# Transposes of the next quad of pair rows, placed between a quad's up and down products

## The chip, the cores and the metric
The kernel runs on one core of a Trainium2 chip. The metric is the device time of one execution in microseconds (us), the median of several runs. The core has a matrix engine (TensorE, PE), a vector engine (VectorE, DVE), a scalar engine (ScalarE, ACT), a general engine (GpSimd, POOL) and a queue engine (SyncE, SP) that issues most DMA transfers. Each engine takes its instructions in the order in which they are written and waits on semaphores for the others. TensorE writes to PSUM, which has eight banks of 128 x 512 float32.

## The reference, cut to what matters
The block is an adaptive layer norm block over x of shape 4 x 512 x 256: a Mamba2-like mixer, then a mixture of experts with two of eight experts per token.

```python
h = _layernorm(x) * (1 + ca) + sa
x = x + ga * _L0_attn_ref(h, ...)          # projection, conv, silu, chunked scan, out_proj
h = _layernorm(x) * (1 + cb) + sb
x = x + gb * _L0_ffn_ref(h, ...)
# in _L0_ffn_ref:
logits = jnp.tanh(xt @ Wg1.T) @ Wg2.T
_, top_idx = jax.lax.top_k(logits, 2)
up = jnp.einsum('td,ehd->teh', xt, Wup) + bup
h = jax.nn.silu(up)
down = jnp.einsum('teh,eoh->teo', h, Wdown) + bdown
out = jnp.einsum('te,teo->to', scores, down)
```

## The kernel before, in words
The four batch rows of 512 tokens go through the mixer one after the other, each in four tiles of 128 tokens. The mixer's steps of a tile are "tr" (transposes of x and products of keys and queries), "bt" (transposes of the keys), "z" and "out" (gating and output projection of the tile before), "state", "norm" and "y".

Rows 0 to 2 use the experts sparsely. GpSimd scatters each token's normed row to the two slots of its experts in DRAM (pair_rows). Tiles of 128 slots, each with one expert, then go through that expert: 23 tiles in a first group (rows 0 and 1), 15 in a second (row 2), four tiles to a quad, so quads 0 to 5 and 6 to 9; quads 5 and 9 have three tiles. A quad has three kinds of steps:
- "gt": TensorE transposes the quad's rows (L1748, two for each tile), ScalarE copies the two halves from PSUM (L1162, two copies).
- "gu" twice, for two tiles each: the up product (L1757, two matmuls for each tile), then silu on ScalarE (L1171, one for each tile).
- "gd" twice: the down product (L1766), a copy on ScalarE (L1182) and a store to pair_out (L1184).

Row 3 uses all experts densely at the end ("hid" L1617, "gate1" L1868, "gate2" L1876, "score", "spread" L1885 and L1894, then "up" L1902, "bc" L1909, "down" L1920). "comb" steps gather each sparse token's two results and add them (POOL L1056, DVE L1579 to L1584).

SyncE loads rows and weights of the pairs (function pairs). The rows of a quad (L841) go to a ring of eight tiles, the weights of a tile (L851, up and down weights together, 256 KB) to a ring of six tiles. So the weights for half a quad are requested when the down product three halves earlier is done (the second half of quad q after the first "gd" of quad q-1), and the rows of quad q+2 once "gt" of quad q is done. Its queue is in order, by quads: rows of quad q+2, weights of the second half of quad q+1, weights of the first half of quad q+2. The whole up and down weights of row 3 (1 MB each, L880 and L882) stand in the same queue, after those of the first half of quad 6 and of quad 7.

The order of all steps is one list, made by program_order. Each engine walks this list and issues its own part of every step. The pair steps are a list of their own (pair_steps, L150), from which program_order takes one at a time: each letter G in the table GAPS takes the next one into a place between the mixer's steps of row 3, and after the mixer they are taken in small batches. Which bank a step uses is fixed by its kind (bank_jobs). During the mixer "gt" uses banks 0 and 1, the first "gu" and "gd" of a quad bank 7, the second bank 2. Bank 7 is also that of "plan" and "bias", bank 2 that of "tr" and "bt". After it "gt" alternates between banks 0, 1 and 3, 4, while "gu" and "gd" use 5 and 6. A step waits until the step that used its bank before has been read.

```python
            for s in part("gt", q, g) + part("gu", q - 1, g) + part("gd", q - 1, g)]
```

Of the kernel before, what the change touches and what calls it, by code (L numbers as in the profile page):

```python
# [95 lines left out]
def program_order():  # L96

    def proj(b, *tiles):
# [8 lines left out]
             ("rows",), *proj(0, 8), *proj(0, 9), *proj(0, 10), *proj(0, 11),  # L107
             *proj(0, z_tiles[2]), ("d_dt", 0), *proj(0, z_tiles[3])]
    pair_work = pair_steps()
    for slot in range(BATCH):  # L110

# [38 lines left out]
def pair_steps():  # L150

    def part(kind, q, group):
        if not FIRST_QUAD[group] <= q < FIRST_QUAD[group] + GROUP_QUADS[group]:
            return []
        return [(kind, q)] if kind == "gt" else [(kind, q, h) for h in range(2)]

    return [s for g in range(2) for q in range(FIRST_QUAD[g], FIRST_QUAD[g] + GROUP_QUADS[g] + 1)
            for s in part("gt", q, g) + part("gu", q - 1, g) + part("gd", q - 1, g)]


def take(steps, count=1):
# [1871 lines left out]
```

How the kernel before makes its waits and increments, by code:

```python
        def wait_bank(eng, job):  # L529
            eng.wait_ge(full[bank_of[job]], use_no[job] + 1)
# [94 lines left out]
        def wait_bank_free(pe, job):  # L625
            if job in before:
                pe.wait_ge(*when_read[before[job]])
# [16 lines left out]
        def general_pe(pe, b, i):  # L644
            n = tile_no(b, i)
            p0, a0, d0 = (g_before(e, n) for e in ("pe", "act", "dve"))
            tok = slice(i * P, (i + 1) * P)
            pe.wait_ge(*when_read[g_after[b, i]])
            for j in range(CT_):
                ins = pe.transpose(g_bank[:, j * P:(j + 1) * P], conv[:, b % 2, j, tok], ident)
            ins.then_inc(g_pe, 1)
            p, a, d = p0 + G_PRE["pe"], a0 + G_PRE["act"], d0 + G_PRE["dve"]
            with pe.Fori(0, LEVELS) as lv:
                pe.wait_ge(g_dve, d + lv * G_LEVEL["dve"])
                pe.wait_ge(g_table, 16 * ((LEVELS + 1) * n + 1) + 16 * lv)
                for w in range(2):
                    ins = pe.matmul(g_bank[:, w * N_HEAD:(w + 1) * N_HEAD], g_tab[:, w, :], dt[:, n, :],
                                    start=True, stop=True)
                ins.then_inc(g_pe, 1)
                pe.wait_ge(g_act, a + 1 + lv * G_LEVEL["act"])
                for par in range(2):
                    if par:
                        pe.wait_ge(g_dve, d + 4 + lv * G_LEVEL["dve"])
# [16 lines left out]
                                start=True, stop=True)  # L680
            ins.then_inc(g_pe, 1)
            pe.wait_ge(g_act, a + 3)
            pe.wait_ge(g_dve, d + 1)
```

## Time and profile before
| | us |
|---|---|
| median of three runs | 456.32 |
| lowest and highest run | 452.03, 462.3 |
| the profiled execution | 454.92 |
| span from its first to its last instruction | 452.7 |
| mean granted clock of TensorE in it | 0.928 of full |

The page gives for each engine the busy time; TensorE's is far the largest share. The timeline gives each stretch of like instructions with its start, its duration and the idle time before it. The arrow names what ended that idle time. Line numbers are those of the kernel file.

### The profile page before, as it was taken

How to read it: one execution, taken by the hardware profiler on the slowest of the kernel's cores; microseconds unless marked ns; L12 is line 12 of the kernel's file. 1: busy time of each engine (PE TensorE's matmuls, PEld its weight loads, DVE VectorE, ACT ScalarE, POOL GpSimd, SP SyncE). 2: the span in 40 equal slices, each digit the busy share in tenths (PEclk: the TensorE clock that was granted, in tenths of full speed). 3: DMA queues.
4: the chain of work that ended last, by engine and by line, in shares of the span. 5: the costliest groups of instructions: out<-in, count | busy, mean ns of one | idle time of the engine just before them, and what ended most of it. 6: DMA issues, size and time to landing. Idle time of an engine off the chain costs nothing.

```text
span 452.7 us, 8779 instructions
## 1 busy us (share of the span) xinstructions
PE 391.1 (86%) x3224; PEld 251.9 (56%) x3224; DVE 289.5 (64%) x624; ACT 166.6 (37%) x291; POOL 138.3 (31%) x170
## 2 busy tenths in 40 slices
PE   7699798888878999798999799776988887988997
PEld 4388342465535556465655465442876776575365
DVE  4733748898894678997658999643643731035566
ACT  1516656542332252342343334022442334354310
POOL 1300200423224243047361208604246100516330
PEclk9859799999988999898999999967998999689999
DMA  8999911200000111002022001106466479997223
GB/s 264 366 385 387 369 66 36 49 13 4 1 2 2 50 25 60 1 2 94 3 72 61 0 3 55 42 2 192 138 196 225 143 236 308 307 301 256 82 70 116
DMA packets 45820, 56.41 MB, mean 125 GB/s; under 512 B 4228, under 2 KB 37676, under 8 KB 45764
## 3 DMA queue, kind: packets, MB, share of 16 engines
q1 hardware_dynamic: 38276, 44.38, 30.0%
q0 software_dynamic: 2304, 6.29, 4.2%
q10 hardware_dynamic: 5184, 4.98, 3.1%
q8 instruction: 36, 0.59, 0.5%
q14 instruction: 20, 0.16, 0.1%
HBM read 32.82 MB, written 22.82 MB: 123 GB/s over the span
## 4 chain that ended last, share of the span: by engine, by line
PE 53%; DVE 27%; issue 7%; DMA 5%; ACT 4%; SPq 2%; POOL 1%; DVEq 0%; ACTq 0%; POOLq 0%
DVE conv L1313 13%; PE ps L1701 13%; PE ps L1757 4%; PE ps L1766 3%; PE ps L1902 3%; PE ps L1920 3%; PE ps L1857 3%; PE ps L1831 3%; PE ps L1780 2%; PE ps L1627 2%; PE ps L1661 2%; DMA hs<-w_pair 2%; PE ps L1818 2%; PE ps L1800 2%; PE ps L1748 2%
## 5 line engine op out<-in xcount | busy, mean ns | idle before, releaser
L1701 PE MATMUL ps<-hT,win 128*128 128x512 f32 x256 | 134.4, 653 | 7.9 <-DVE conv L1313 6.8
L1313 DVE SCALAR_TENSOR_TENSOR conv<-ps,small,conv 128x511 f32<-128x511 f32 x144 | 106.6, 746 | 31.2 <-ACT conv L1141 27.8
L1701 PEld LDWEIGHTS ps<-hT,win 128*128 128x128 f32 x256 | 48.2, 205 | 52.3 <-issue 38.5
L1141 ACT ACTIVATE conv<-ps,small 128x512 f32<-128x512 f32 x48 | 37.2, 775 | 78.1 <-PE ps L1701 78.1
L945 POOL TENSOR_SCALAR rst<-mv 128x1 f32<-128x1 f32 x16 | 3.6, 228 | 133.8 <-DVE mv L1263 133.8
L1070 ACT ACTIVATE conv<-conv 128x512 f32<-128x512 f32 x48 | 29.8, 624 | 29.0 <-DVE conv L1313 29.0
L1056 POOL DMA_INDIRECT conv<-pair_out,ysloti x24 | 24.2, 1008 | 38.9 <-DVE x L1584 25.2
L1857 PE MATMUL ps<-wog,yT 128*128 128x256 f32 x128 | 32.1, 395 | 1.6 <-issue 1.6
L1857 PEld LDWEIGHTS ps<-wog,yT 128*128 128x128 f32 x128 | 24.9, 200 | 11.0 <-issue 8.2
L1627 PE MATMUL ps<-cst,conv 128*128 128x128 f32 x128 | 20.0, 278 | 9.3 <-issue 2.6
L1627 PEld LDWEIGHTS ps<-cst,conv 128*128 128x128 f32 x128 | 14.5, 141 | 21.9 <-issue 14.4
L1037 POOL DMA_INDIRECT pair_rows<-hs,sloti x24 | 24.1, 1006 | 6.9 <-issue 6.9
L1011 POOL TENSOR_TENSOR xv<-xtok,fv 128x512 f32<-128x512 f32 x16 | 17.9, 1116 | 27.2 <-ACT xtok L1197 27.1
L1757 PE MATMUL ps<-conv,hs 128*128 128x128 f32 x152 | 21.7, 290 | 4.9 <-DMA hs<-w_pair 3.9
L1800 PEld LDWEIGHTS ps<-xv,btok 64*64 64x64 f32 x448 | 13.5, 146 | 20.4 <-issue 13.6
L1800 PE MATMUL ps<-xv,btok 64*64 64x64 f32 x448 | 15.7, 237 | 9.4 <-ACT btok L1204 3.4
L1757 PEld LDWEIGHTS ps<-conv,hs 128*128 128x128 f32 x152 | 19.5, 200 | 7.2 <-issue 4.4
L1146 ACT ACTIVATE sz<-ps,small 128x512 f32<-128x512 f32 x16 | 10.9, 684 | 32.9 <-PE ps L1701 20.8
L1766 PE MATMUL ps<-hs,conv 128*128 128x256 f32 x76 | 21.1, 417 | 0.9 <-DVE hT L1570 0.8
L1831 PE MATMUL ps<-xv,gm 64*64 64x64 f32 x512 | 19.2, 227 | 2.2 <-PE ps L1818 0.9
L1831 PEld LDWEIGHTS ps<-xv,gm 64*64 64x64 f32 x512 | 16.9, 140 | 4.5 <-PE ps L1818 4.5
L1171 ACT ACTIVATE conv<-ps,bupt 128x128 f32<-128x128 f32 x38 | 11.9, 364 | 20.3 <-PE ps L1757 20.3
(189 smaller groups left out, 619.0 us busy)
## 6 DMA issues: line engine op xcount, KB each, us to landing
pair_rows<-zrow SPq DMA_DIRECT2D x1, 12288.0 KB, 43.8
hs<-w_pair SPq DMA_DIRECT2D x38, 256.0 KB, 4.1
conv<-pair_rows SPq DMA_DIRECT2D x38, 128.0 KB, 2.6
pair_out<-conv ACTq DMA_DIRECT2D x18, 256.0 KB, 4.6
conv<-x SPq DMA_DIRECT2D x4, 512.0 KB, 7.5
wog<-w_out_T SPq DMA_DIRECT2D x4, 512.0 KB, 3.9
win<-w_in_T SPq DMA_DIRECT2D x2, 512.0 KB, 7.8
hs<-w_mod SPq DMA_DIRECT2D x1, 1024.0 KB, 9.7
```

The source lines that it names most:

```text
L1037: pool.indirect_dma_start(xs_d, bass.IndirectOffsetOnAxis(routed(sloti, b, k, i), 0), hb[b][:, i, :], None, bounds_check=N_SLOT - 1, oob_i ...
L1056: pool.indirect_dma_start(yg[:, n % 4, k, :], None, ys_d[g], bass.IndirectOffsetOnAxis(routed(ysloti, b, k, i), 0), bounds_check=GROUP_TIL ...
L1070: act.activation(dst, dst, ACT.Silu).then_inc(silu_done, 1)
L1141: act.activation(conv[:, b % 2, m, :], bank(step), ACT.Identity, bias=cb[:, m:m + 1], scale=cw[:, m, KSIZE - 1:KSIZE]).then_inc(tap0, 1)
L1313: dve.scalar_tensor_tensor(out=dst, in0=bank(("proj", b, m))[:, 0:SEQ - s], scalar=cw[:, m, KSIZE - 1 - s:KSIZE - s], in1=dst, op0=ALU.mul ...
L1627: ins = pe.transpose(bank(job)[:, tile_cols(j)], conv[:, b % 2, base + j, tile_cols(i)], ident)
L1701: ins = pe.matmul(bank(step), win[:, k, m * P:(m + 1) * P], hT[:, k, b * SEQ:(b + 1) * SEQ], start=(k == 0), stop=(k == KD - 1))
L1757: ins = pe.matmul(bank(step)[:, tile_cols(t % 2)], wt[:, t % W_RING, k * P:(k + 1) * P], hg[:, q % 2, k, tile_cols(t % QUAD)], start=(k == ...
L1766: ins = pe.matmul(bank(step)[:, j * DM:(j + 1) * DM], hq[:, q % 2, tile_cols(t % QUAD)], wt[:, t % W_RING, KD * D_EXP:], start=True, stop= ...
L1800: ins = pe.matmul(ps[64 * par:64 * par + 64, bank_of[job], j * CHUNK:(j + 1) * CHUNK], btok[rows, n % 2, g * 64:(g + 1) * 64], xv[rows, n ...
L1831: last = pe.matmul(ps[rows, bank_of[job], j * CHUNK:(j + 1) * CHUNK], gm[rows, n % 2, par, j * CHUNK:(j + 1) * CHUNK], xv[rows, n % 2, g * ...
L1857: ins = pe.matmul(bank(step)[:, 0:DM], yT[:, n % 2, m, :], wog[:, m, :], start=(m == 0), stop=(m == CT_ - 1))
```

## The change
In the list of pair steps each round q held the transposes of quad q, then the up products of quad q-1, then the down products of quad q-1. Now the up products of quad q-1 come first, then the transposes of quad q, then the down products. Within a group the first "gt" and the last "gu" and "gd" have no partner and stay as they were. The number of steps in the list is the same, so each place that takes one from it gets another step at the same place.

```diff
@@ -155,7 +155,7 @@
         return [(kind, q)] if kind == "gt" else [(kind, q, h) for h in range(2)]
 
     return [s for g in range(2) for q in range(FIRST_QUAD[g], FIRST_QUAD[g] + GROUP_QUADS[g] + 1)
-            for s in part("gt", q, g) + part("gu", q - 1, g) + part("gd", q - 1, g)]
+            for s in part("gu", q - 1, g) + part("gt", q, g) + part("gd", q - 1, g)]
```

TensorE and ScalarE get another order; SyncE, GpSimd and VectorE keep theirs. Two places on TensorE follow. In the names L1748 is "gt", L1757 "gu", L1766 "gd".

The first is in the mixer, from the "bias" and "out" of tile 1 of row 3 to its "y" (L1729 is "plan", L1818 and L1831 "y"). Before:

```order
L1737 MATMUL ps<-bdg,sT 128x256 x2
L1857 MATMUL ps<-wog,yT 128x256 x4
L1748 MATMUL ps<-cst,conv 128x128 x8
L1757 MATMUL ps<-conv,hs 128x128 x4
L1729 MATMUL ps<-macc,onesb 128x8
L1818 MATMUL ps<-st,conv 64x64 x16
L1831 MATMUL ps<-xv,gm 64x64 x16
```

Now:

```order
L1737 MATMUL ps<-bdg,sT 128x256 x2
L1857 MATMUL ps<-wog,yT 128x256 x4
L1757 MATMUL ps<-conv,hs 128x128 x8
L1729 MATMUL ps<-macc,onesb 128x8
L1818 MATMUL ps<-st,conv 64x64 x16
L1831 MATMUL ps<-xv,gm 64x64 x16
```

The transposes of quad 3 left the place in front; both up products of quad 2 stand there together, and the transposes follow behind "y".

The second is after the mixer, from the "gt" of quad 6 and "hid" (L1617) on to the down products of quad 7. Before:

```order
L1748 MATMUL ps<-cst,conv 128x128 x8
L1617 MATMUL ps<-cst,xn 128x128 x8
L1748 MATMUL ps<-cst,conv 128x128 x8
L1757 MATMUL ps<-conv,hs 128x128 x4
L1868 MATMUL ps<-hT,wg 8x512 x2
L1757 MATMUL ps<-conv,hs 128x128 x4
L1766 MATMUL ps<-hs,conv 128x256 x4
L1876 MATMUL ps<-wg,sT 128x8 x4
L1748 MATMUL ps<-cst,conv 128x128 x8
L1757 MATMUL ps<-conv,hs 128x128 x8
L1766 MATMUL ps<-hs,conv 128x256 x4
```

Now:

```order
L1748 MATMUL ps<-cst,conv 128x128 x8
L1617 MATMUL ps<-cst,xn 128x128 x8
L1757 MATMUL ps<-conv,hs 128x128 x8
L1868 MATMUL ps<-hT,wg 8x512 x2
L1748 MATMUL ps<-cst,conv 128x128 x8
L1766 MATMUL ps<-hs,conv 128x256 x4
L1876 MATMUL ps<-wg,sT 128x8 x4
L1757 MATMUL ps<-conv,hs 128x128 x8
L1748 MATMUL ps<-cst,conv 128x128 x8
L1766 MATMUL ps<-hs,conv 128x256 x4
```

Both up products of quad 6 now stand ahead of "gate1" (L1868) and of the transposes of quad 7; those of quad 7 stand ahead of the transposes of quad 8, which come right before the down products of quad 7.

## Rows read from the trace of the kernel before

**Rows 1.** The page, part 1: busy us, share of the span, instructions.
```profile
PE 391.1 (86%) x3224; PEld 251.9 (56%) x3224; DVE 289.5 (64%) x624; ACT 166.6 (37%) x291; POOL 138.3 (31%) x170
```

**Rows 2.** TensorE's waits from 330 to 416 us: total us, times, longest.
```profile
PE ps L1757 <- DMA hs<-w_pair: 3.9, 2, 1.9
PE ps L1748 <- DMA conv<-pair_rows: 3.6, 3, 3.1
PE ps L1627 <- ACT conv L1171: 1.5, 2, 0.8
...
PE ps L1729 <- ACT conv L1171: 0.7, 1, 0.7
```

**Rows 3.** Timeline of TensorE from 330 to 363: start, us, what, idle before.
```profile
337.79 0.66 PE L1627 MATMUL ps<-cst,conv 128*128 128x128 f32 x4 [0.72 <-ACT conv L1171]
...
340.72 1.98 PE L1766 MATMUL ps<-hs,conv 128*128 128x256 f32 x4 [0.78 <-DVE hT L1570]
...
348.15 1.04 PE L1748 MATMUL ps<-cst,conv 128*128 128x128 f32 x8
349.02 1.06 PE L1757 MATMUL ps<-conv,hs 128*128 128x128 f32 x8
350.80 0.18 PE L1729 MATMUL ps<-macc,onesb 128*128 128x8 bf16 x1 [0.72 <-ACT conv L1171]
...
354.88 0.63 PE L1627 MATMUL ps<-cst,conv 128*128 128x128 f32 x4 [0.81 <-ACT conv L1171]
...
362.69 1.16 PE L1757 MATMUL ps<-conv,hs 128*128 128x128 f32 x8
```

**Rows 4.** The same from 380 to 415.
```profile
380.88 1.04 PE L1617 MATMUL ps<-cst,xn 128*128 128x128 f32 x8
385.00 0.30 PE L1748 MATMUL ps<-cst,conv 128*128 128x128 f32 x1 [3.09 <-DMA conv<-pair_rows]
...
386.31 1.70 PE L1748 MATMUL ps<-cst,conv 128*128 128x128 f32 x6 [0.15 <-DMA conv<-pair_rows]
...
389.64 3.06 PE L1868 MATMUL ps<-hT,wg 128*8 128x512 f32 x4
...
400.94 0.71 PE L1757 MATMUL ps<-conv,hs 128*128 128x128 f32 x4 [1.95 <-DMA hs<-w_pair]
...
405.55 2.17 PE L1757 MATMUL ps<-conv,hs 128*128 128x128 f32 x16
...
413.30 0.68 PE L1757 MATMUL ps<-conv,hs 128*128 128x128 f32 x4 [1.91 <-DMA hs<-w_pair]
```

**Rows 5.** Timeline of ScalarE: silu of quad 1, copies of quad 6.
```profile
337.11 0.63 ACT L1171 ACTIVATE conv<-ps,bupt 128x128 f32<-128x128 f32 x2 [0.27 <-PE ps L1757]
...
382.60 1.08 ACT L1162 ACTIVATE conv<-ps 128x512 f32<-128x512 f32 x2 [0.47 <-ACT conv L1182]
```

**Rows 6.** Timeline of SyncE: requests of pair weights.
```profile
357.69 1.97 SPq L851 DMA_DIRECT2D hs<-w_pair  x4
...
382.52 2.03 SPq L851 DMA_DIRECT2D hs<-w_pair  x4
...
394.87 2.00 SPq L851 DMA_DIRECT2D hs<-w_pair  x4
...
402.83 7.25 SPq L851 DMA_DIRECT2D hs<-w_pair  x5
```

**Rows 7.** DMA issues by size, us to landing, at 358.0 and at 382.9.
```profile
hs<-w_pair SPq DMA_DIRECT2D x2, 256.0 KB, 3.2
...
hs<-w_pair SPq DMA_DIRECT2D x1, 256.0 KB, 5.1
```

**Rows 8.** Windows: us, busy PE PEld DVE ACT POOL, granted clock, DMA share, GB/s.
```profile
341.00:342.00 1.00, 1.00 (x3) 0.80 (x3) 0.00 (x0) 0.00 (x0) 0.69 (x2) 0.50 0.34 107
...
386.00:392.00 6.00, 5.84 (x18) 3.30 (x18) 0.00 (x0) 1.82 (x4) 3.26 (x4) 0.50 1.06 370
...
403.00:406.00 3.00, 3.00 (x14) 2.35 (x13) 0.19 (x1) 1.31 (x4) 0.00 (x0) 0.55 0.74 212
```

## The prediction
> **What bounds the kernel now.** Part 1 of the page comes first. It shows TensorE busy for 391.1 us of a span of 452.7 [rows 1]; no other engine is over 64%. So time is gained only where TensorE stands idle or runs at its lower clock. The pair steps (gt, gu, gd) fill the stretch from about 318 to 415 us; the change touches nothing outside. I then read TensorE's waits in that stretch [rows 2]. The large ones are for transfers: 3.9 us for pair weights and 3.6 us for pair rows. Two smaller ones are for ScalarE, which has to empty a PSUM bank before a later step may write it: 1.5 us over two waits at L1627, 0.7 us at L1729. After the last down product, which follows the last row of [rows 4], TensorE does only the dense products of row 3, with no wait of note. So whatever moves the end of the last pair product moves the end of the kernel by as much, as long as VectorE keeps up.
>
> The timeline of the attention part shows where the small waits are [rows 3]. The transposes of keys (bt) at 337.79 waited 0.72 us behind an up product of quad 1, because both use bank 2. The plan product at 350.80 waited 0.72 us behind the first up product of quad 2 (bank 7). The transposes (tr) at 354.88 waited 0.81 us behind the second (bank 2). In each case ScalarE's two silu passes take 0.63 us and start when the product is full [rows 5].
>
> The timeline of the tail has the large ones [rows 4]. Transposes of quad 7 waited 3.09 us for their rows, up to 385.00, and their last part began at 386.31. A second tile of the up products of quad 7 waited 1.95 us, up to 400.94. The same of quad 9 waited 1.91 us, up to 413.30. The weight waits close a ring: the second pair of weights of quad q is requested when the first down product of quad q-1 has ended, and that request stands in SyncE's queue at 394.87 for quad 7 and 402.83 for quad 8 [rows 6].
>
> Last, the granted clock [rows 8]. It is 0.50, the 1.2 GHz level, in 341 to 342 and in 386 to 392. In 403 to 406 it is 0.55, so nearly all of that stretch is at the lower level. Each time it fell after TensorE had stood idle: 0.72 and 0.78 us shortly before the first [rows 3], 3.09 us before the second, 1.95 us before the third.
>
> **The change, part by part.** No instruction is added or removed. SyncE, GpSimd and VectorE keep their order; TensorE and ScalarE get eight transposes (six for quads 5 and 9) and two copies later, behind the up products. The cost is therefore only in what waits.
>
> (a) The three bank waits in the attention part. The moved transposes take 0.87 us (348.15 to 349.02) [rows 3]. In quad 1 they now stand between the second up product and bt: 0.87 us covers the wait of 0.72. In quad 2 both up products come together, so the second (about 1 us) stands between the first and the plan product: 0.72 us goes. The tr that waited 0.81 us now has the plan, the outputs (y) and the transposes in front of it. Sum: 0.72 + 0.72 + 0.81 = 2.25 us gained. ScalarE does the same copies later, but between 337 and 360 it has idle time before nearly each of them. What would uncover the waits again is a copy of ScalarE in front of the silu; there is none, as the silu passes now come first.
>
> (b) Weights asked for earlier in TensorE's order. The up products of quad 3 begin 0.87 us sooner after the down products of quad 2 that free their slots. Requested at 357.69, the two transfers take 3.2 us on average and 2.8 the first [rows 6, 7], so the second, issued some 0.4 us later, lands at about 358.1 + 3.6 = 361.7. Its product stood at about 363.2 before. The up products would now begin at 360.2 in the old count, and the second tile of the second product at 361.55. I add 0.15 us; it could be nothing, or 1.5 us if the transfer takes 5.1 us as one does at 382.9 [rows 7].
>
> (c) Quads 6 and 7 in the tail. Before, TensorE did the transposes of quad 7 (waiting for rows until 386.3), up, gate1, up, then down. Now both up products of quad 6 come first, then gate1, then the transposes. The first up product needs the copies that ScalarE makes from 382.60 for 1.08 us [rows 5], so it runs at 383.7 to 384.7, inside the old wait of 3.09 us. The second needs weights that SyncE requests from 382.52 [rows 6]; the second of the two lands at 382.9 + 5.1 = 388.0 [rows 7]. So the old wait of 3.09 us for rows becomes 1.8 us for the copies and some 3 us for these weights: the hole is refilled. From 388.0: half an up product 0.6, gate1 at the lower clock 3.06 to 3.6 (take 3.6) [rows 4], transposes 0.9, first down product 1.0: end at 394.1. Before it ended at 394.7, when the next weights were requested [rows 6]. Gain 0.6 us.
>
> (d) The ring. From the first down product of quad 6 to the second tile of quad 7's up product is one weight transfer, 394.7 to 400.94, unchanged. But what followed at once was the first down product of quad 7, and now the transposes of quad 8 stand between: loss 0.87 us. For quad 8 the product had no wait (sixteen matmuls in 2.17 us from 405.55 [rows 4]), the weights having landed at about 403.2 + 3.6 = 406.8 against a need at 407.1. Now the second tile cannot begin before 4.0 us after the down product of quad 7; adding 0.55 for the tile and 0.75 for six transposes gives 5.3 where the old order took about 4.9: loss 0.4 us. Quad 9 has no transposes behind it and keeps its 1.91 us. Tail: -0.6 + 0.87 + 0.4 = +0.7 us.
>
> Sum: -2.25 + 0.15 + 0.7 = **-1.4 us**. The profiled execution took 454.92 us (span 452.7) and would take 453.5. The median of the three runs is 1.4 us above it, so I forecast **454.9 us** against 456.32.
>
> At (c) a page bears on the clock. The trace has sixteen transposes up to 381.9, then the hole, and the lower clock in 386 to 392 [rows 4, 8]. The Trainium skill, "TensorE: Matmul & The Clock Gate", Part 4: PE-mode transpose, says that the full clock does not engage for transposes, since they do not count as busy in the same way. By that rule real products in the hole in place of transposes speak for a higher clock (third rival below), and transposes put into the ring at (d) against it. In this trace eight transposes took 1.04 us and eight up products 1.06 [rows 3], so transposes alone are no slower.
>
> **The rivals.**
> Second: the ring decides, slower. Quads 7, 8 and 9 each get transposes into the cycle "down, weights, up, down". If TensorE's longer idle time in front of quad 7's second tile (2.8 us where it was 1.95) holds the clock low, the inserted transposes cost 1.7, 1.7 and 1.5 us, not 0.87, 0.87 and 0.75; with 2.25 taken off and 0.6 not gained that is 4.9 - 2.25 = +2.7 us: 459.0. For it: the clock is already low in 403 to 406 [rows 8], and quad 8's weights land barely in time. Against it: only two of the three insertions lie in the cycle fully. It decides once the weight transfers take over about 5.5 us from request to use, as one of quad 7's did (394.87 to 400.94).
> Third: the clock stays up. If the filled waits in front of 341 keep it from falling there, some 3 us of work at half speed become 1.5; and if up products inside the hole at 382 shorten the low stretch of six us [rows 8] by half, another 1.5. With the -1.4 us: -4.4, so 451.9. For it: each fall followed idle time. Against it: TensorE is idle in the new order at 381.9 to 383.7 and at 384.7 to 388, more than before in sum, and the 0.78 us wait for VectorE near 340 stays [rows 3].
> Fourth: nothing moves. The 2.25 us are gained in front of SyncE's work for quads 5 to 7, but weights of quads 3 and 4 land late by 1.5 us and the tail loses the rest: 456.3. For it: the DMA engines have no free time in 386 to 392 (share 1.06 [rows 8]). Against it: SyncE's requests follow TensorE's down products, so they shift with it.
> The page "TensorE: Matmul & The Clock Gate" of the Trainium skill, HAM oscillation, says that waits for transfers between bursts of matmuls drop the clock each time; that is the second rival's mechanism, and the low clock in 403 to 406 after a wait of 1.95 us agrees.
>
> **How the numbers follow.** Chances: the forecast 0.42, the ring 0.22, the clock 0.18, nothing 0.18. The forecast's own range is 453.4 (weights never late, gate1 at 3.06) to 457.0 (1.5 us at (b), 0.7 at half clock in (d)). All four lie within 2%, about what a measurement of this kernel can tell from no change: 9.1 us. The clock rival would have to double its gain to pass it (0.06), the ring rival to pay its price three times (0.06); 0.88 stays for within 2%. The three runs of before lie between 452.0 and 462.3, so a median of another set can be off by several us. The range is 449.5 to 460.
>
> **What would show it.** Right: no idle time in front of bt, plan and tr; two up products of a quad back to back in attention; up products of quad 6 inside 383 to 389 with a wait for weights in their second; the first down product of quad 6 ending near 392.0 (394.7 less 2.1 and 0.6); a wait of over 2 us for weights in quad 7; transposes of quad 9 behind a short wait in quad 8. Wrong: waits at L1627 behind ScalarE as before; a weight wait of over 1 us in quad 3 or 4; a full clock in 385 to 392, or a low one over all of 400 to 408. The forecast would fall if the last pair product ends more than 3 us from 413.9.

## The result, and the profile after
The change measured 461.96 us (median of four runs, 458.8 to 462.5) against 454.40 us for before (four runs): a ratio of 1.0144, with a 95% interval of 1.0081 to 1.0207. The interval lies above 1, the time above the range of 449.5 to 460.0 and on the other side of the forecast of 1.4 us less. Twelve more runs of the change and 68 more of before, made beside the experiments, moved this. Over 16 runs the change has a mean of 456.6 us (444.0 to 463.2), and over all 72 runs before has 456.8 us (446.2 to 466.5): a ratio of 0.9995, with an interval of 0.993 to 1.006 from drawing the runs again. So the order by itself changes nothing that these runs can see, and the question is why the first four runs stood so high and where the expected gain is.

Page of the change, part 1, to set beside [rows 1]; TensorE is busy 5.0 us more for the same 3224 matmuls.

```profile
PE 396.1 (86%) x3224; PEld 257.1 (56%) x3224; DVE 290.7 (63%) x624; ACT 166.3 (36%) x291; POOL 138.3 (30%) x170
```

TensorE's waits of the change from 318 to 424 us (line, releaser, total us, times, longest), to set beside [rows 2]:

```profile
PE ps L1757 <- DMA hs<-w_pair: 8.7, 6, 2.8
PE ps L1757 <- issue: 1.9, 1, 1.9
PE ps L1748 <- issue: 1.7, 1, 1.7
PE ps L1885 <- issue: 1.0, 1, 1.0
PE ps L1780 <- issue: 1.0, 1, 1.0
```

The 3.6 us for pair rows and the 1.5 and 0.7 us for banks are gone. Waits for weights went from 3.9 us in two places to 8.7 in six. "issue" is time in which the engine waited for nothing that the profile shows; there is more of it.

Timeline of TensorE of the change in the mixer (start, us, what, idle before), to set beside [rows 3]:

```profile
337.04 0.66 PE L1627 MATMUL ps<-cst,conv 128*128 128x128 f32 x4
...
346.58 3.78 PE L1857 MATMUL ps<-wog,yT 128*128 128x256 f32 x8
350.15 2.50 PE L1757 MATMUL ps<-conv,hs 128*128 128x128 f32 x16
352.49 0.17 PE L1729 MATMUL ps<-macc,onesb 128*128 128x8 bf16 x1
...
355.52 0.60 PE L1627 MATMUL ps<-cst,conv 128*128 128x128 f32 x4
...
357.74 0.56 PE L1780 MATMUL ps<-conv 64*64 64x64 f32 x11 [1.01 <-issue]
...
363.80 0.71 PE L1757 MATMUL ps<-conv,hs 128*128 128x128 f32 x4 [0.19 <-DMA hs<-w_pair]
...
375.35 0.70 PE L1748 MATMUL ps<-cst,conv 128*128 128x128 f32 x5 [1.72 <-issue]
```

The three steps that had waited for a bank (337.04, 352.49, 355.52) follow without a wait. The sixteen up products before the plan took 2.50 us and the output product before them 3.78, because the clock was low. Two stalls of 1.01 and 1.72 us stand inside runs of like instructions.

The same in the tail, to set beside [rows 4]:

```profile
386.75 1.13 PE L1757 MATMUL ps<-conv,hs 128*128 128x128 f32 x8 [1.87 <-issue]
390.65 2.05 PE L1757 MATMUL ps<-conv,hs 128*128 128x128 f32 x8 [2.78 <-DMA hs<-w_pair]
392.63 3.38 PE L1868 MATMUL ps<-hT,wg 128*8 128x512 f32 x4
...
402.94 0.71 PE L1757 MATMUL ps<-conv,hs 128*128 128x128 f32 x4 [0.81 <-DMA hs<-w_pair]
...
409.09 2.31 PE L1757 MATMUL ps<-conv,hs 128*128 128x128 f32 x8 [1.85 <-DMA hs<-w_pair]
...
418.85 0.68 PE L1757 MATMUL ps<-conv,hs 128*128 128x128 f32 x4 [2.41 <-DMA hs<-w_pair]
```

The old wait of 3.09 us for rows is filled by the first up product of quad 6 and opened again by 1.87 us for ScalarE's copies and 2.78 us for weights. The profile puts the 1.87 us to "issue", but ScalarE's two copies end at 386.64 and the product starts at 386.75:

```profile
385.56 1.08 ACT L1162 ACTIVATE conv<-ps 128x512 f32<-128x512 f32 x2 [0.47 <-ACT conv L1182]
```

Quad 8, which had no wait, has one of 1.85 us. The last pair product ends 6.7 us later than before, at 421.94 in place of 415.28. First its row in before, then in the change:

```profile
413.82 1.46 PE L1766 MATMUL ps<-hs,conv 128*128 128x256 f32 x6
...
419.37 2.57 PE L1766 MATMUL ps<-hs,conv 128*128 128x256 f32 x6
```

Requests of weights by SyncE in the change, to set beside [rows 6]:

```profile
359.58 1.97 SPq L851 DMA_DIRECT2D hs<-w_pair  x4
...
398.11 1.98 SPq L851 DMA_DIRECT2D hs<-w_pair  x4
...
405.60 9.53 SPq L851 DMA_DIRECT2D hs<-w_pair  x5
```

From the request at 405.60 to the end of the second up product of quad 8 (409.09 + 2.31) 5.8 us pass. Windows of the change (us, busy time of PE, PEld, DVE, ACT, POOL, granted clock, DMA share, GB/s), to set beside [rows 8]:

```profile
342.00:352.00 10.00, 10.00 (x45) 7.50 (x39) 3.42 (x8) 0.80 (x2) 4.87 (x7) 0.53 0.74 248
...
389.00:396.00 7.00, 5.35 (x13) 2.22 (x14) 0.00 (x0) 0.62 (x2) 4.03 (x4) 0.52 1.06 365
...
410.00:413.00 3.00, 2.90 (x15) 2.56 (x14) 2.83 (x8) 1.40 (x4) 1.27 (x2) 0.54 0.45 165
```

In 342 to 352 TensorE was busy for all of the 10 us at about half clock; before had some 3 us there. This stretch alone explains about 3.4 us of the profiled difference.

**How far the clock explains a single run.** Each of the 68 later runs of before, and every run of the other kernels, gives its span and mean granted clock. With S the span and c the mean clock, the time at the lower of the two levels is 2(1-c)S: 65 us for the profiled run of before (c = 0.928). Over the 68 runs it goes from 41 to 85 us. A straight line through them gives 0.39 us of run time for each us at the lower level (correlation 0.93). So the same kernel differs by 20 us from one run to the next, mostly by this. Taking half the low time off each run leaves 424.8 us for before with a scatter of 2.1 us, where the raw scatter is 4.6. I call that the adjusted time and use it for what an edit does apart from the clock.

Half is right only if TensorE works through all of the low time and everything else waits for it. The runs themselves say 0.39, so the last column has the same with 0.39 of the low time taken off. Where the two columns disagree about a difference from before, nothing is shown.

| kernel | runs | mean us | low-clock us | adjusted us | with 0.39 |
|---|---|---|---|---|---|
| before | 68 | 456.9 | 64.1 | 424.8 | 431.9 |
| the change, all | 16 | 456.6 | 63.8 | 424.7 | 431.7 |
| the change, first four | 4 | 461.3 | 72.8 | 424.9 | 432.9 |
| quads 7 to 9 only | 9 | 457.9 | 61.8 | 427.0 | 433.8 |
| quads 1 to 5 only | 4 | 452.0 | 56.3 | 423.9 | 430.1 |
| quad 7 only | 10 | 455.5 | 62.4 | 424.3 | 431.2 |
| quads 1 to 5 and 7 | 10 | 452.3 | 52.9 | 425.8 | 431.6 |
| quads 1 to 5, 8, 9 | 4 | 456.9 | 59.1 | 427.4 | 433.9 |
| eight weight tiles, old order | 16 | 455.6 | 64.6 | 423.3 | 430.4 |
| eight, quads 7 to 9 | 10 | 452.6 | 62.1 | 421.5 | 428.3 |
| eight, quads 1 to 5 | 4 | 445.3 | 47.9 | 421.4 | 426.7 |
| eight, the change | 10 | 443.4 | 48.9 | 419.0 | 424.3 |
| the change, waits filled | 4 | 448.9 | 44.0 | 426.9 | 431.7 |
| old order, waits filled | 4 | 454.1 | 56.3 | 426.0 | 432.2 |

A difference from before in the adjusted column has a standard error of 0.4 to 0.7 us for nine runs and more, and of 0.7 to 1.7 us for four.

Much of the low time lies where no edit reaches. From about 23 to 35 us, long before the pair steps, TensorE was at the lower level for 10.2 us in eight of the 17 profiles and not at all in nine. The old order with eight tiles was profiled twice, low in the first and not in the second:

```profile
26.00:34.00 8.00, 8.00 (x31) 6.72 (x31) 0.95 (x2) 0.69 (x2) 0.00 (x0) 0.50 1.09 385
...
26.00:34.00 8.00, 8.00 (x58) 6.75 (x57) 2.60 (x4) 2.37 (x5) 0.00 (x0) 1.00 1.09 385
```

By half of the low time that alone is some 5 us between two runs.

The ratios given with intervals leave out runs over 1.5% above the fastest of their kernel, so that some differ from the quotient of the medians and lean on how fast the luckiest run was; the table has every run.

### The profile page after: what moved, and what is told of

Its sections match the earlier page's. It is cut to its first block, busy times and chain, and to the rows that moved or that the text cites. A ratio compares the mean times of both kernels' runs of the same rounds, so it can differ in the third digit from the quotient of the medians.

```text
span 459.9 us, 8779 instructions
## 1 busy us (share of the span) xinstructions
PE 396.1 (86%) x3224; PEld 257.1 (56%) x3224; DVE 290.7 (63%) x624; ACT 166.3 (36%) x291; POOL 138.3 (30%) x170
## 4 chain that ended last, share of the span: by engine, by line
PE 52%; DVE 27%; issue 7%; DMA 6%; ACT 3%; SPq 2%; POOL 1%; DVEq 0%; POOLq 0%; ACTq 0%
DVE conv L1313 13%; PE ps L1701 13%; DMA hs<-w_pair 5%; PE ps L1902 3%; PE ps L1766 3%; PE ps L1920 3%; PE ps L1757 3%; PE ps L1831 3%; PE ps L1857 3%; PE ps L1780 3%; PE ps L1627 2%; PE ps L1661 2%; PE ps L1748 2%; PE ps L1818 2%; PE ps L1800 2%
## 5 line engine op out<-in xcount | busy, mean ns | idle before, releaser
L1757 PE MATMUL ps<-conv,hs 128*128 128x128 f32 x152 | 24.5, 311 | 10.9 <-DMA hs<-w_pair 8.7
L1757 PEld LDWEIGHTS ps<-conv,hs 128*128 128x128 f32 x152 | 21.6, 216 | 13.4 <-issue 10.4
L1627 PE MATMUL ps<-cst,conv 128*128 128x128 f32 x128 | 21.7, 296 | 6.4 <-ACT conv L1070 2.4
L1627 PEld LDWEIGHTS ps<-cst,conv 128*128 128x128 f32 x128 | 15.9, 151 | 18.0 <-issue 11.2
L1831 PE MATMUL ps<-xv,gm 64*64 64x64 f32 x512 | 20.0, 233 | 2.3 <-PE ps L1818 1.1
L1766 PE MATMUL ps<-hs,conv 128*128 128x256 f32 x76 | 21.1, 417 | 0.9 <-DVE hT L1570 0.8
L1831 PEld LDWEIGHTS ps<-xv,gm 64*64 64x64 f32 x512 | 17.7, 145 | 4.6 <-PE ps L1818 4.6
```

The source lines that it names most:

```text
L1627: ins = pe.transpose(bank(job)[:, tile_cols(j)], conv[:, b % 2, base + j, tile_cols(i)], ident)
L1757: ins = pe.matmul(bank(step)[:, tile_cols(t % 2)], wt[:, t % W_RING, k * P:(k + 1) * P], hg[:, q % 2, k, tile_cols(t % QUAD)], start=(k == ...
L1766: ins = pe.matmul(bank(step)[:, j * DM:(j + 1) * DM], hq[:, q % 2, tile_cols(t % QUAD)], wt[:, t % W_RING, KD * D_EXP:], start=True, stop= ...
L1831: last = pe.matmul(ps[rows, bank_of[job], j * CHUNK:(j + 1) * CHUNK], gm[rows, n % 2, par, j * CHUNK:(j + 1) * CHUNK], xv[rows, n % 2, g * ...
```

## The experiments
I compared five theories. A: the ring of weight tiles in the tail sets the loss. B: the attention part does, by its clock. C: each half is harmless, but they work against each other. D: the change moves time from waiting for rows to waiting for weights, and pays once the weights come earlier. E: the longer ring helps by itself. A and B stood before any of these runs. C was added after the first four, when A was also restated: the parts add up, and the first runs of the change fell together by the clock. D and E came after eight, and the later runs test them.

**Parts of the change.** Each of the next runs places only some quads in the new order:

```diff
-            for s in part("gu", q - 1, g) + part("gt", q, g) + part("gd", q - 1, g)]
+            for s in (part("gu", q - 1, g) + part("gt", q, g) if q in (7, 8, 9)
+                      else part("gt", q, g) + part("gu", q - 1, g)) + part("gd", q - 1, g)]
```

Quads 7 to 9, after the mixer.

> Only the transposes of quads 7, 8 and 9 (after the mixer) are placed behind the up products; quads 1 to 5 keep the old order. Theory A (the ring: transposes inside the cycle down product, weight transfer, up product, down product, with the clock falling in the longer waits, set the loss): nearly the whole loss of the change is here, +4 to +6 us over before. Theory B (the attention part: the new order there leaves TensorE at its lower clock from 341.7 to 351.9 us, 10.2 us where it was 3.4): only +0 to +2 us. The two profiles, laid over each other at the first transposes, put +3.6 us into the tail.

Measured: 454.9 us against 456.6, ratio 0.9926 (0.988 to 0.998). The adjusted time is 2.1 us above before (1.9 with 0.39). So the tail costs about 2 us, not 4 to 6, and theory A in its strong form falls. The ratio below 1 does not show this: it leaves four of the nine runs out, and the mean of all nine is 1.0 us above that of before. Its profile had the same 8.7 us of waits for weights as the change, and one thing that B did not allow: in the mixer, where this kernel is the old one word for word, the clock was low for 13 us.

```profile
339.00:352.00 13.00, 13.00 (x64) 9.56 (x64) 3.42 (x8) 2.09 (x4) 5.69 (x8) 0.51 0.69 215
```

So the long low stretch is not the change's doing. That takes away what theory B rested on.

Quads 1 to 5, in the mixer (the list in the edit reads 1, 2, 3, 4, 5).

> Only the transposes of quads 1 to 5 (in the attention part) are placed behind the up products; the tail keeps the old order. Theory A: -2 us (the three bank waits of 0.72, 0.72 and 0.81 us are gone and nothing else moves). Theory B: +4 to +6 us, with the lower clock held for about 10 us near 341 to 352, in the same place as with the whole change. If one execution's clock was an accident, the time lies near -2 us and the profile shows a low stretch of 3.4 us or none.

Measured: 451.4 us, ratio 0.9876 (0.981 to 0.994), adjusted 1.0 us below before, or 1.8 with 0.39. Theory B falls. This is the gain that the sum had put at 2.1 us; four runs do not tell 1.0 from 2.1.

Quad 7 alone.

> Only the transposes of quad 7 are placed behind the up products of quad 6, the one place where a product was to fill a wait of 3.09 us. Theory A: -0.6 us, as quads 8 and 9 stay out of the ring. Theory B: -0.6 us too. Over +1 us would say that filling the hole costs by itself (the weights of quad 6 are awaited behind the products that used to be covered by the wait for rows).

Measured: 455.3 us, ratio 0.996 (0.979 to 1.014), adjusted 0.5 us below before, or 0.7 with 0.39. The interval is too wide to judge by. The adjusted figure fits the 0.6 us of the forecast, but its standard error is as large. Its profile again shows the old order of the mixer at low clock:

```profile
334.00:347.00 13.00, 13.00 (x66) 9.64 (x65) 3.44 (x8) 2.39 (x4) 5.65 (x7) 0.51 0.70 220
```

**The change again.**

> The change itself once more, beside the parts of it. The parts alone gave 0.9926 (quads 7 to 9), 0.9876 (quads 1 to 5) and 0.9964 (quad 7) of before, so as a plain sum the whole would lie near 0.98, while it measured 1.0144 in four runs. Theory A (the parts add up, and those four runs fell together on an unlucky pattern of the clock): 0.985 to 1.00. Theory C (the two halves work against each other: with the attention part faster, the tail waits longer for weights and drops the clock): 1.01 to 1.02 again.

Measured: 460.0 us median of six (444.0 to 463.2) against 457.6; adjusted 424.4. The lowest run, 444.0 us, had a mean clock of 0.958 and the highest, 463.2 us, one of 0.919. The median left A and C both open; the adjusted time speaks for A as restated. A third set came later:

> The change once more. Its ten runs so far have a mean of 458.8 us against 457.1 us for before, and both scatter by about 5 us with the low-clock time of the single execution. If the change costs by itself: mean above 459 us. If the order alone is worth nothing at this ring and the first four runs were the upper end of the scatter: mean 454 to 459 us. In both cases the time less half the low-clock time should stay near 424.6 us, 0 to 1 us below that of before.

Measured: 453.1 us median of six (444.3 to 458.7) against 455.5; adjusted 424.8. The mean, 452.9 us, is just below both forecasts. The first reading, that the order costs by itself, falls.

**Which part meets which.** Quads 1 to 5 with quad 7, and quads 1 to 5 with 8 and 9:

> Quads 1 to 5 and 7 in the new order, 8 and 9 in the old one. Theory A: 0.98 to 0.99 (-0.6 us to the run with quads 1 to 5 alone). Theory C: if the cost lies in quad 7, where TensorE waits for weights of quad 6 in place of the rows, about 1.005 or more; if it lies in quads 8 and 9, 0.98 to 0.99.

Measured: 451.9 us against 457.6, ratio 1.006 (0.998 to 1.014), adjusted 1.0 us above before, or 0.3 below with 0.39. The ratio was a miss for A, and the median and the interval point to different sides here, so I draw nothing from it alone.

> Quads 1 to 5, 8 and 9 in the new order, 7 in the old one. Theory A: 0.98 to 0.995. Theory C with its cost in the transposes inside the ring (quads 8 and 9, 0.87 and 0.75 us each, more at the lower clock): 1.00 to 1.01.

Measured: 457.3 us, ratio 1.011 (0.999 to 1.024), adjusted 2.5 us above before. Both kernels that have quads 8 and 9 in the new order without all the rest (quads 7 to 9, and this one) stand 2.1 and 2.5 us up, or 1.9 and 2.0 with 0.39; those without them stand between 1.0 below and 1.0 above. That would put the transposes inside the ring at about 2 us, where the sum had 1.3. The whole change has them too, though, and is not up (-0.2).

**A longer ring.** Eight weight tiles in place of six; each pair of weights is requested at the same place of SyncE's queue, but for half a quad further on.

```diff
-W_RING = 6
+W_RING = 8
...
+        wt_own = sb("wt_own", [P, 2, SEQ])
...
-        wt = hs[:, N_EXP - W_RING:, :]
+        def wt_of(t):
+            r = t % W_RING
+            return hs[:, 2 + r, :] if r < 6 else wt_own[:, r - 6, :]
...
                 load_weights(2)
+                load_weights(3)
...
-                        if 2 * q + h + 3 < 2 * N_QUAD:
-                            load_weights(2 * q + h + 3)
+                        if 2 * q + h + 4 < 2 * N_QUAD:
+                            load_weights(2 * q + h + 4)
```

With the change:

> The whole change, with a ring of eight weight tiles in place of six, so that each pair of weights is requested one half quad earlier at the same place of SyncE's queue. Theory A: the waits for weights (8.7 us in six places with the change) fall under 3 us and the time to about 455 us or below. Theory B: the waits fall all the same, but the attention part keeps its low clock, and the time stays at 458 us or more.

Measured: 441.7 us, ratio 0.968 (0.964 to 0.973), and TensorE waited for no weights. With the old order:

> The old order with a ring of eight weight tiles. The change with that ring gave 441.7 us (0.9683). If the ring of six is what spoils the change (theory C), the old order profits less from the longer ring, as fewer of its waits are for weights (3.9 us in two places, against 8.7 in six): 447 to 452 us, and the change is worth 1 to 2% beside it. If the ring is worth the same to both orders: the difference between this and 441.7 us is what the change gives or takes, and under theory A that is 2 to 4 us in its favour.

Measured: 460.9 us, ratio 1.014 (0.994 to 1.033). The 447 to 452 us that I expected were a miss. The waits of TensorE in this kernel tell why:

```profile
PE ps L1753 <- DMA conv<-pair_rows: 9.1, 6, 3.8
PE ps L1873 <- ACT hT L1218: 1.5, 1, 1.5
PE ps L1632 <- ACT conv L1176: 1.5, 2, 0.8
```

The waits for weights are gone, but in the old order TensorE then stands in front of the transposes and waits 9.1 us for rows. That is theory D. The clock adds to it: these four runs were low for 72 us on average, 8 more than before. Both were run again:

> The change with eight weight tiles, once more, to tell a lasting gain from the scatter of single executions (before ran at 446 to 466 us). Theory D (the change gives the pair rows more time and takes time from the pair weights; with weights asked for half a quad earlier neither is awaited): ratio near 0.965, 440 to 444 us, and TensorE's waits for rows and weights together under 1 us. If the first four runs were luck: 0.98 to 1.00, 448 to 457 us.

Measured: 443.8 us (440.8 to 450.4), ratio 0.977 (0.969 to 0.985), a smaller gain than the 0.965 expected; adjusted 418.7. All waits of TensorE over 1 us in this stretch:

```profile
PE ps L1763 <- issue: 2.7, 1, 2.7
PE ps L1763 <- ACT conv L1188: 2.2, 2, 1.4
PE ps L1786 <- issue: 1.3, 1, 1.3
PE ps L1754 <- issue: 1.1, 1, 1.1
PE ps L1891 <- issue: 1.0, 1, 1.0
```

No load is among them. But a transfer stands behind the two largest: ScalarE's copies after a down product (L1188) wait for earlier stores of results (pair_out) before they may run.

```profile
374.60 0.38 ACT L1188 ACTIVATE conv<-ps 128x256 f32<-128x256 f32 x1 [2.23 <-DMA pair_out<-conv]
375.01 0.34 ACTq L1190 DMA_DIRECT2D pair_out<-conv  x1
375.45 1.08 ACT L1168 ACTIVATE conv<-ps 128x512 f32<-128x512 f32 x2 [0.47 <-ACT conv L1188]
...
393.12 0.60 ACT L1188 ACTIVATE conv<-ps 128x512 f32<-128x512 f32 x1 [1.99 <-DMA pair_out<-conv]
```

The up product that the profile calls stalled for 2.7 us by "issue" starts at 376.64, right after the copies of its rows (L1168) end at 376.53, and they had stood behind the copy that waited 2.23 us for a store. In before and in the change with six tiles the same copy waited 1.38 us. So with loads out of the way the stores of results come next; no run here gives them more room. The other three stalls of about 1 us the profile does not explain.

> The old order with eight weight tiles, once more. Its profile showed 9.1 us of waits for pair rows and none for pair weights. Theory D: again 8 to 10 us of waits for rows, and no gain over before: ratio 0.99 to 1.015. Theory E (the longer ring helps by itself): below 0.98.

Measured: 451.1 us, ratio 0.9955 (0.989 to 1.002), adjusted 423.1. The waits for rows are there again, 7.4 us in three places, from the timeline:

```profile
382.73 0.70 PE L1753 MATMUL ps<-cst,conv 128*128 128x128 f32 x2 [4.16 <-DMA conv<-pair_rows]
383.63 1.67 PE L1753 MATMUL ps<-cst,conv 128*128 128x128 f32 x6 [0.19 <-DMA conv<-pair_rows]
...
400.49 1.71 PE L1753 MATMUL ps<-cst,conv 128*128 128x128 f32 x6 [3.00 <-DMA conv<-pair_rows]
```

Over both sets the order is worth 4.3 us adjusted with eight tiles (419.0 against 423.3), or 6.1 with 0.39, where it is worth 0.2 us with six. As measured it is 12 us; the rest is the clock, low for 48.9 us against 64.6. The ring alone gives the old order 1.6 us adjusted, so theory E holds for a small part. Half of either order:

> Eight weight tiles, new order for quads 7 to 9 only. The old order with this ring waited for rows in six places: 1.7 us for quad 1, 4.0 us for quad 7 and 3.4 us for quad 9. Theory D: the waits of quads 7 and 9 go, that of quad 1 and the bank waits of 2.25 us stay, so 444 to 449 us. Theory E: as the old order with the ring, 455 us or more.

Measured: 451.9 us, ratio 0.991 (0.985 to 0.997), adjusted 421.5; no wait for rows or weights over 1 us. The waits went as D says. The time is above the 444 to 449 us that I gave: the clock was low for 62 us on average.

> Eight weight tiles, new order for quads 1 to 5 only. Adjusted for half the low-clock time, eight tiles gave 423.0 to 424.0 us with the old order, 421.5 with quads 7 to 9 moved and 418.7 to 419.4 with the whole change. If the two parts add up: about 421 us adjusted, the waits for banks (2.2 us) gone and the waits for rows of quads 7 and 9 still 6 to 7 us; 447 to 453 us as measured.

Measured: 445.4 us, just below the 447 to 453 us expected, ratio 0.988 (0.954 to 1.021), adjusted 421.4, with 6.8 us of waits for rows. In adjusted time the two parts add up: 423.3 less 1.8 less 1.9 is 419.6, and the whole has 419.0.

**Waits filled with work.** The next kernel has the change and the ring of six, and does products that nobody reads where TensorE waits for weights in the tail:

```diff
+                    if q >= 6 and h == 1:
+                        for _ in range(6):
+                            pe.matmul(bank(step)[:, 0:256], ident, cst[:, 0:256], start=True, stop=True)
                     for t in quad_tiles(q, h):
                         pe.wait_ge(ld_wt[t % W_RING], 16 * uses_to(t, W_RING))
```

> The change with the ring of six. In quads 6 to 9 TensorE does six products of 128x256 more (cst by the identity, into the bank that the next product overwrites) in front of the second up product, where it waits 1.8 to 3.5 us for weights in each quad. They add 24 products of about 0.23 us, 5.6 us of work, inside 8.3 us of waits. If the clock falls in the tail because of those waits: the low stretches near 410 and 420 us are gone, and the time is 2 to 5 us below the change's 460. If the waits alone matter: no change, or up to 2 us more where the extra work sticks out.

Measured: 448.0 us (445.6 to 453.9), ratio 0.983 (0.973 to 0.993). The waits for weights fell from 8.7 to 2.4 us. The adjusted time rose by 2.2 us, which would be the work that sticks out, but with 0.39 it is the same as that of the change, so that cost is not shown. The kernel is 7.7 us faster than the change by the means, with low time of 44.0 us against 63.8. From 347 us on, up to 440, the clock never fell:

```profile
346.00:440.00 94.00, 88.80 (x541) 65.08 (x540) 41.67 (x105) 33.86 (x73) 28.04 (x30) 1.00 0.63 205
```

The old order treated in the same way, with twelve such products ahead of the transposes of quad 7 and six ahead of the second up product of quads 7 and 9:

> The old order with the ring of six. TensorE does twelve products of 128x256 more in front of the transposes of quad 7 (wait of 3.1 us for rows) and six in front of the second up product of quads 7 and 9 (waits of 1.9 us for weights): 24 in sum, as in the change with filled waits (448.0 us). If filling the waits of either order keeps the clock up in the tail: 448 to 453 us, with no low stretch between 380 and 415 us. If only the new order profits: 456 us or more.

Measured: 454.1 us, above the 448 to 453 us expected, ratio 1.011 (0.974 to 1.048), inconclusive as a time. The profile shows the same effect on the clock:

```profile
340.00:445.00 105.00, 99.95 (x652) 73.80 (x647) 48.97 (x127) 36.32 (x78) 32.74 (x36) 1.00 0.65 215
```

All 15 profiles of kernels without such work have at least one low stretch between 360 and 425 us, and the two with it have none. So in the tail the low clock hangs on TensorE's idle time, and useless work in it keeps the clock up. Two limits belong to this. Not each wait does it: the third profile of the change was low from 382 to 390, during and after a wait of 3.47 us, and then stayed at full level for 30 us over five waits for weights of 0.6 to 1.7 us:

```profile
390.00:420.00 30.00, 24.58 (x128) 17.13 (x126) 12.32 (x37) 14.40 (x33) 11.82 (x12) 1.00 0.72 235
```

And the waits need not be for weights: with eight tiles the change waited for none and was still low from 391 to 398 in one profile and from 377 to 382 in the other, behind other idle time. The three profiles of the change have 6.8 to 13.6 us at the lower level in the tail, worth 3.4 to 6.8 us of time at half; the rest of the 7.7 us must lie in stretches that the filling does not touch.

## Why the prediction was wrong, point by point
**The bank waits (a)** were right: all three are gone, by 2.25 us. But quads 1 to 5 alone gave 1.0 us adjusted, not 2.1. The rest may be stalls of kind "issue", which were in no term of the sum, and they go with the order. In all seven profiles with the old order of quads 1 to 5 there is one, inside the up products of quad 4, of 0.8 to 1.3 us (mean 1.0). In all ten with the new order there is one of 0.8 to 2.4 us after one transpose of quad 5 (mean 1.54), and in eight of them another of 0.5 to 1.3 us after 21 products of L1780 (0.8 over the ten). That is 1.3 us more, and 2.1 less 1.3 is 0.8. The match is not proof: the 1.0 has a standard error of 0.9 and becomes 1.8 with 0.39, and no run takes the stalls away. What they wait for stays open.

**Late weights in quad 3 (b)**: forecast 0.15 us, measured 0.19. Right.

**The hole in quads 6 and 7 (c)**: right. It was forecast to be refilled by 1.8 us for copies and some 3 for weights, and shows 1.87 and 2.78. Quad 7 alone has 0.5 us of the 0.6.

**The ring (d)** was right in mechanism and too small. Quad 8 was to lose 0.4 us; it waited 1.85. The sum took the second weight transfer to land 4.0 us after the down product. From the request to the end of the up product it then had 4.55 us, and the profile has 5.8, part of it at low clock. In quad 7 the forecast sign, a wait of over 2 us for weights, did not come: 0.61 and 0.81 us, as these weights were used 4.8 us after their request (398.11 to 402.94) and not 6.1 as before. Quads 7 to 9 together cost 2.1 us adjusted against +0.7 forecast. The prediction's own sign against itself did come: the last pair product was to end within 3 us of 413.9 and ended at 421.94.

**The sum** was -1.4 us. Over 16 runs it is -0.2, adjusted and as measured alike. The two parts by themselves give -1.0 and +2.1. Their standard errors are 0.6 to 0.9 us each, so that the remaining 1.3 us between them and the whole is not settled. Its own range does not come out either: the lower end was given as 453.4, while the two terms named with it, 0.15 at (b) and 0.54 for gate1, give 454.2.

**The step that failed** is the last one, from the sum to a time and a range. It took the low-clock stretches of one execution as fixed, gave 0.7 us for them in the forecast's own range, and read the scatter of three runs of before as a matter of "several us". A run's time at the lower clock goes from 41 to 85 us with nothing changed in the kernel, and the time by 20 us. The first four runs of the change had 73 us on average, 9 more than its 16 and 9 more than before. At half that is the whole 4.5 us by which their mean stood above that of before; at 0.39 it is 3.4 us, and the 1.0 us left is within the error of four runs. Their interval is narrow as they happened to agree; it does not hold what the next sets show (460.0 and 453.1 us). So the height of the first result was bad luck. The third set alone, 453.1 us, would have seemed to confirm the forecast, and that by luck as well.

**The rivals.** "The ring decides" had the right mechanism, but as a lasting loss of 2.7 us it is not there. "The clock stays up" came partly true in the mixer. In the ten profiles with quads 1 to 5 in the new order, the longest low stretch between 330 and 357 us was 10 us long in three, 3 us in two and absent in five. In the seven with the old order it was 13 to 14 us in five, 3 us in one and absent in one. Against it stand the tail's longer waits. "Nothing moves" names the outcome at six tiles. Half of its reason held, that a gain in the mixer is lost again in the tail. The other half did not: the weights of quad 3 landed 0.19 us late, not 1.5.

On the rules cited: the one that waits for transfers drop the clock ("TensorE: Matmul & The Clock Gate" of the Trainium skill, HAM oscillation; the waits there are of 3 to 5 us) is borne out in part. Before fell after 1.95 us and 3.09 us, and the filled waits kept the clock up, but five waits of 0.6 to 1.7 us left it at full level in the third profile of the change. The one on transposes is not tested by any run here.

## What to carry to other kernels
An order on one engine trades one transfer's slack for another's: here the rows got more time and the weights less, so the reordering was worth nothing until the weights were asked for half a quad earlier, and the longer ring was worth 1.6 us adjusted in the old order. Together they are worth 5.9 us adjusted, and gave 441.7 and 443.8 us, the best of this study, in edits that each look nearly useless alone. And before a difference of 1% is believed, look at each run's clock: runs of one set can agree and still stand together at one end of the kernel's scatter.

## What the runs showed of the hardware that I had not expected
The same kernel on one core ran from 446.2 to 466.5 us, and the time follows the share at the 1.2 GHz level with a correlation of 0.93. TensorE stayed at that level for 13 us while it was busy all the time (13.00 of 13.00 us, clock 0.51), and it rose by itself later; so being busy in the profile's sense does not bring the clock back at once. With products whose result is overwritten in its waits it stayed at full level over 94 us with 88.8 us of busy time, and the kernel got faster by doing more. And the same instructions at the same place, from 23 to 35 us, ran at the lower level in eight profiles and at full level in nine.
